# A tuned attention kernel: GroupNorm applied as centred output or as gain and shift, and the expert matmuls in pairs or in fours

### Which function is being tuned?

```python
q, k, v = proj(Wq, bq), proj(Wk, bk), proj(Wv, bv)          # heads of 8
attn = softmax(einsum('bhnd,bhmd->bhnm', q, k) * scale)
out = einsum('bhnm,bhmd->bhnd', attn, v) @ Wo.T + bo         # (2, 1024, 64)
og = out.reshape(b, 8, 8, h, w)                              # groups of 8 channels
og = (og - mean(og)) * rsqrt(var(og) + 1e-5)
x = og * gn_w + gn_b + x                                     # called t1 in the kernel
t = tokens(x)
t = t + linear_attention(ln(t))                              # 4 layers of 8 heads
t = t + moe(ln(t))                                           # softmax router, top 2 of 8 experts
```

### What does the change do?

In the GroupNorm, the mean with the output bias is formed on DVE, and one matmul gives its negative group average. DVE, not ACT, forms the deviation's square and adds it to the variance ahead of the second matmul. The matmuls that subtracted the mean in PSUM are gone. Gain and shift are applied instead: ACT writes gain * y + shift for columns 0 to 511 and DVE adds x; for columns 512 to 1023 DVE adds the shift to x first and then takes gain * y plus that. The addition of gn_b to all of x, and the making of a matrix on GpSimd, are gone. Two groups of keep-warm matmuls change from 8 and 2 to 10 and 7, and one of 22 is added ahead of the centring. In the expert stage PE takes the experts in fours, with four broadcasts between them.

```diff
@@ -127,7 +127,7 @@
         rb_sb = sb("rb_sb", [P, E])
         consts_sb = sb("consts_sb", [P, 6, P])
         eye2_sb = sb("eye2_sb", [P, C])
-        ident, centre, neg_avg, avg, off_avg, ident_n = (consts_sb[:, i, :] for i in range(6))
+        ident, centre, neg_avg, avg, diag_mask, ident_n = (consts_sb[:, i, :] for i in range(6))
         weight_sb = sb("weight_sb", [P, E])
         cbf_sb = sb("cbf_sb", [P, 1 + E // 2, P], BF16)
         ident_bf = cbf_sb[:, 0, :]
@@ -162,14 +162,14 @@
         res = spare_q[:, 4 * N:5 * N]
         scaled = spare_q[:, 5 * N:5 * N + SCALED * NH].rearrange("p (i n) -> p i n", n=NH)
         spare = probs[:].rearrange("p u j n -> p (u j n)").rearrange("p (a n) -> p a n", n=N)
-        t1, z_t, t2 = (spare[:, i, :] for i in range(1, 4))
+        aff, t1, z_t, t2 = (spare[:, i, :] for i in range(4))
         gate_copy = spare[:, 4, :].rearrange("p (i n) -> p i n", n=NH)
         z, sq = (spare[:, i, :].rearrange("p (t c) -> p t c", c=P) for i in (6, 7))
         attn_t = sb("attn_t", [P, N])
         fill = attn_t[0:SPLIT, :].rearrange("p (v n) -> p v n", v=2)
         bn = sb("bn", [P, N // QB, 6])
         mv = sb("mv", [P, 2])
-        neg_mean, off_sq, grstd, gain = (sb(n, [P, 1]) for n in ("neg_mean", "off_sq", "grstd", "gain"))
+        neg_mean, mean_b, diff, dev, grstd, gain, shift = (sb(n, [P, 1]) for n in ("neg_mean", "mean_b", "diff", "dev", "grstd", "gain", "shift"))
         ssq = sb("ssq", [P, TT * B])
         rstd = sb("rstd", [P, TT * B])
         var_eps = sb("var_eps", [P, TT * B])
@@ -205,8 +205,8 @@
             "warm w_rep_zero in_x0 in_x1 in_w in_cols in_eye in_wqk1 in_v in_c in_bv idle_ready eye_rep_ready tops_zero marks_ready w_rep_ready  fill_ready padded in_fill "
             "eps_ready attn_t_by_act share_ready halves_zero in_gates maxima_done small_full rep_cols_ready rep_full rep_act rep_dve rep_pool first_row_in ident_r_ready v_out parts0 parts0_in parts1 in_rest zeroed_v v_ready qk_full v_full "
             "slot_full slot_free st_full st_done rden_ready normed last_full last_normed attn_t_full attn_t_copied pv_done o_copied out_written pool_chain max_split "
-            "dve_chain proj_full crw_full crw_ready mean_ready off_full mean_full neg_mean_ready off_sq_ready var_full centred off_avg_ready "
-            "x_shifted t1_ready cen1_full sq1_ready z_ready gram0_full zt_full zt_ready gv_full gv_act gv_dve "
+            "dve_chain proj_full crw_full crw_ready mean_ready mean_full dev_ready var_full "
+            "aff_ready affine_done t1_ready cen1_full sq1_ready z_ready gram0_full zt_full zt_ready gv_full gv_act gv_dve "
             "m_full w_ready u_full u_ready tt_full tt_ready gram_full gram_ready attn2_full t2_ready cen2_full sq2_ready "
             "y_ready yt_full yt_ready logits_read delta_ready exp2_ready gate_zeroed gate_split gt_full "
             "gt0_ready var_ready root_ready rstd_ready gt1_ready gb_full gb_copied scaled_dve scaled_pool moe_done out_done expb_split").split()
@@ -705,30 +705,13 @@
             nc.tensor.matmul(psum[:, 6, 0:B * E], centre, rw_sb[:], start=True, stop=True).then_inc(S["crw_full"], 1)
-            def column(bank, left, right, start, stop):
-                return nc.tensor.matmul(psum[:, bank, 0:1], left, right, start=start, stop=stop, skip_group_check=True)
-
-            def subtract_mean(i):
-
-                first, end = PIECES[i]
-                n = (end - first) * P
-                nc.tensor.matmul(psum[:, PROJ_BANKS[i], 0:n], ident, neg_mean[:].broadcast_to([P, n]),
-                                 start=False, stop=True, skip_group_check=True).then_inc(S["centred"], 1)
-
-            pe.wait_ge(S["off_avg_ready"], 1)
-            for bank in (4, 0):
-                column(bank, off_avg, cols_sb[:, 1:2], True, False)
-            keep_warm(8, PV_BANK)
+            keep_warm(10, PV_BANK)
             pe.wait_ge(S["mean_ready"], 1)
-            column(4, off_avg, mv[:, 0:1], False, True).then_inc(S["off_full"], 1)
-            column(0, neg_avg, mv[:, 0:1], False, True).then_inc(S["mean_full"], 1)
-            column(5, avg, mv[:, 1:2], True, False)
-            keep_warm(2, PV_BANK)
-            pe.wait_ge(S["off_sq_ready"], 1)
-            column(5, avg, off_sq[:], False, True).then_inc(S["var_full"], 1)
-            pe.wait_ge(S["neg_mean_ready"], 1)
-            for i in (1, 2, 0):
-                subtract_mean(i)
+            nc.tensor.matmul(psum[:, 4, 0:1], neg_avg, mean_b[:], start=True, stop=True).then_inc(S["mean_full"], 1)
+            keep_warm(7, PV_BANK)
+            pe.wait_ge(S["dev_ready"], 1)
+            nc.tensor.matmul(psum[:, 5, 0:1], avg, dev[:], start=True, stop=True).then_inc(S["var_full"], 1)
+            keep_warm(22, PV_BANK)
             for n, i in enumerate(LN1_ORDER):
                 pe.wait_ge(S["t1_ready"], n + 1)
@@ -883,12 +866,19 @@
             broadcasts(0, 4)
             expert_bias(0)
-            broadcasts(4, SCALED)
-            for first in range(0, len(MOE), B):
-                if first == len(MOE) // 2:
-                    expert_bias(1)
-                experts(first)
-                broadcasts(first + SCALED, min(first + SCALED + B, len(MOE)))
+            broadcasts(4, 6)
+            experts(0)
+            experts(2)
+            broadcasts(6, 10)
+            experts(4)
+            experts(6)
+            broadcasts(10, 14)
+            expert_bias(1)
+            experts(8)
+            experts(10)
+            broadcasts(14, 16)
+            experts(12)
+            experts(14)
         @block.gpsimd
         def _(pool):
@@ -999,9 +989,6 @@
                     if hf == HALVES - 1:
                         pad(1)
                 if blk == 11:
-                    pool.wait_ge(S["in_eye"], 16)
-                    pool.wait_ge(S["in_rest"], 16 * IN_REST)
-                    nc.gpsimd.tensor_tensor(off_avg, ident, neg_avg, ALU.add).then_inc(S["off_avg_ready"], 1)
                     pool.wait_ge(S["in_gates"], 16 * IN_GATES)
                     split(expb_sb[:], [expb_part[:, s, :] for s in range(3)], expb_rest[:], "expb_split")
             for blk in range(len(BLOCKS) - NORM_LAG, LAST):
@@ -1104,12 +1091,13 @@
                 act.wait_ge(S["var_ready"], i)
                 nc.scalar.activation(root[:, 0:n], ssq[:, 0:n], ACT.Sqrt, bias=eps_col[:], scale=1.0 / C).then_inc(S["root_ready"], 1)
-            act.wait_ge(S["off_full"], 1)
-            nc.scalar.activation(off_sq[:], psum[:, 4, 0:1], ACT.Square).then_inc(S["off_sq_ready"], 1)
             act.wait_ge(S["eps_ready"], 1)
             act.wait_ge(S["var_full"], 1)
             nc.scalar.activation(root[:, 0:1], psum[:, 5, 0:1], ACT.Sqrt, bias=eps_col[:]).then_inc(S["root_ready"], 1)
+            act.wait_ge(S["aff_ready"], 1)
+            nc.scalar.activation(aff[:, 0:NH], psum[:, PROJ_BANKS[0], :], ACT.Identity,
+                                 bias=shift[:], scale=gain[:]).then_inc(S["affine_done"], 1)
             for n, i in enumerate(LN1_ORDER):
                 act.wait_ge(S["cen1_full"], n + 1)
                 nc.scalar.activation(sq[:, QUARTER * i:QUARTER * (i + 1), :],
@@ -1231,11 +1219,6 @@
                     V.tensor_tensor(negmax[:, i, :], half_max[:, i, 0, :], half_max[:, i, 1, :], ALU.min).then_inc(S["maxima_done"], 1)
                 if v % TT == NORM_AFTER and blk >= NORM_LAG:
                     denominators(blk - NORM_LAG)
-            dve.wait_ge(S["rep_full"], len(CHUNKS))
-            dve.wait_ge(S["qk_full"], HALVES)
-            dve.wait_ge(S["v_full"], 2)
-            dve.wait_ge(S["st_full"], st_index["qk", 1, 0] + 1)
-            V.tensor_scalar(x_sb[:], x_sb[:], cols_sb[:, 3:4], None, ALU.add).then_inc(S["x_shifted"], 1)
             for blk in range(len(BLOCKS) - NORM_LAG, LAST):
                 denominators(blk)
@@ -1269,9 +1252,14 @@
             link(statistics(2))
-            V.bn_aggr(mv[:], bn[:].rearrange("p a b -> p (a b)")).then_inc(S["mean_ready"], 1)
+            link(V.bn_aggr(mv[:], bn[:].rearrange("p a b -> p (a b)")))
+            V.tensor_tensor(mean_b[:], mv[:, 0:1], cols_sb[:, 1:2], ALU.add).then_inc(S["mean_ready"], 1)
             dve.wait_ge(S["mean_full"], 1)
-            V.tensor_copy(neg_mean[:], psum[:, 0, 0:1]).then_inc(S["neg_mean_ready"], 1)
+            dve.wait_ge(S["mean_ready"], 1)
+            link(V.tensor_tensor(diff[:], psum[:, 4, 0:1], mean_b[:], ALU.add))
+            V.scalar_tensor_tensor(out=dev[:], in0=diff[:], scalar=diff[:], in1=mv[:, 1:2], op0=ALU.mult,
+                                   op1=ALU.add).then_inc(S["dev_ready"], 1)
+            link(V.tensor_tensor(neg_mean[:], psum[:, 4, 0:1], cols_sb[:, 1:2], ALU.add))
             def reciprocal_root(i, variance, scale, out, n):
@@ -1294,13 +1282,23 @@
             link(reciprocal_root(0, psum[:, 5, 0:1], 1.0, grstd[:], 1))
             link(V.tensor_tensor(gain[:], grstd[:], cols_sb[:, 2:3], ALU.mult))
```

(22 more changed lines are left out.)

### What did one profiled run look like?

One profiled execution on the slowest core, in us unless ns is written; L12 is line 12 of the kernel. 1 busy time (PEld: TensorE's weight loads), 2 busy tenths in 40 slices (PEclk: granted clock), 3 DMA queues, 4 the chain that ended last, 5 costly groups with the idle time before them and its releaser, 6 DMA issues.

```text
span 247.9 us, 6318 instructions
## 1 busy us (share of the span) xinstructions
PE 235.2 (95%) x2394; PEld 129.3 (52%) x2395; DVE 198.4 (80%) x428; ACT 175.8 (71%) x364; POOL 47.2 (19%) x85
## 2 busy tenths in 40 slices
PE   7999999999999999999999999998899898789894
PEld 6355454555555555555555555554344775558421
DVE  2899788999999999999999999999101583249873
ACT  2635649998998899988989889898698222228710
POOL 6974089110010100100104001010100000000250
PEclk9999999999999999999999999999799999999999
DMA  5014400252033030360300000000000000000002
GB/s 138 0 63 170 116 4 0 56 203 66 12 83 82 9 89 24 83 206 4 101 1 3 1 3 2 4 5 0 4 0 4 0 0 3 0 3 0 4 0 85
DMA packets 6102, 10.10 MB, mean 41 GB/s; under 512 B 2240, under 2 KB 3840, under 8 KB 5944
## 3 DMA queue, kind: packets, MB, share of 16 engines
q1 hardware_dynamic: 6072, 9.70, 13.2%
HBM read 6.84 MB, written 2.62 MB: 38 GB/s over the span
## 4 chain that ended last, share of the span: by engine, by line
PE 83%; DVE 9%; ACT 3%; issue 2%; DMA 1%; POOL 0%; DVEq 0%; SPq 0%; ACTq 0%
PE psum L580 25%; PE psum L485 18%; PE psum L519 16%; DVE half_max L1227 4%; PE psum L873 3%; PE psum L550 2%; PE psum L449 1%; PE psum L782 1%; DMA wqk_sb<-in_wqk 1%; PE psum L543 1%; PE psum L537 1%; PE psum L461 1%; PE psum L618 1%; PE psum L772 1%; PE psum L761 1%
## 5 line engine op out<-in xcount | busy, mean ns | idle before, releaser
L1227 DVE TENSOR_REDUCE half_max<-psum 128x1 f32<-128x512 f32 x256 | 157.4, 681 | 4.2 <-PE psum L485 3.3
L1066 ACT ACTIVATE probs<-psum 128x512 f32<-128x512 f32 x228 | 120.2, 604 | 13.8 <-PE psum L519 11.2
L485 PE MATMUL psum<-kop,qop 64*128 64x512 f32 x256 | 87.5, 440 | 0.3 <-DVE kop L1207 0.2
L519 PE MATMUL psum<-qop,kop 64*128 64x512 f32 x256 | 84.2, 445 | 0.5 <-ACT qop L1071 0.4
L580 PE MATMUL psum<-probs,v_aug 128*32 128x256 f32 (+1 forms) x1296 | 73.7, 344 | 0.5 <-ACT o_sb L1055 0.5
L519 PEld LDWEIGHTS psum<-qop,kop 64*128 64x128 f32 x256 | 39.8, 186 | 20.5 <-ACT probs L1066 9.7
L580 PEld LDWEIGHTS psum<-probs,v_aug 128*32 128x32 f32 x1296 | 32.7, 110 | 33.5 <-issue 21.7
L485 PEld LDWEIGHTS psum<-kop,qop 64*128 64x128 f32 x256 | 40.7, 184 | 17.6 <-DVE half_max L1227 8.0
L951 POOL TENSOR_TENSOR attn<-o_tok,rden 128x64 f32<-128x64 f32 x15 | 4.4, 295 | 102.9 <-DVE rden L1216 69.4
L1062 ACT ACTIVATE probs<-psum 128x1024 f32<-128x1024 f32 x14 | 13.6, 1031 | 1.9 <-PE psum L519 1.8
L1216 DVE RECIPROCAL rden<-o_tok 128x8 f32<-128x8 f32 x15 | 2.9, 195 | 13.8 <-ACT o_tok L1085 13.8
(11 more groups left out here) (186 smaller groups left out, 196.7 us busy)
## 6 DMA issues: line engine op xcount, KB each, us to landing
parts_scratch<-early SPq DMA_DIRECT2D x4, 512.0 KB, 3.2
qop<-parts_scratch SPq DMA_DIRECT2D x28, 64.0 KB
vt_sb<-in_vt SPq DMA_DIRECT2D x1, 1024.0 KB, 4.8
kop<-parts_scratch SPq DMA_DIRECT2D x14, 64.0 KB
kop<-parts_scratch SPq DMA_DIRECT2D x28, 32.0 KB
x_sb<-in_x SPq DMA_DIRECT2D x2, 256.0 KB, 3.1
q_pair<-in_q_pairs SPq DMA_DIRECT2D x1, 512.0 KB, 3.5
qop<-max_row SPq DMA_DIRECT2D x28, 4.0 KB
```

Of the source, the lines that this page charges most:

```text
L485: last = nc.tensor.matmul(psum[:, m % MAX_BANKS, :], qop[at, b * PP + pp, qh * NH + t * P:qh * NH + (t + 1) * P], kop[at, b * PP + pp, c * ...
L519: last = nc.tensor.matmul(psum[:, bank, :], kop[at, b * PP + pp, mt * P:(mt + 1) * P], qop[at, b * PP + pp, qh * NH:(qh + 1) * NH], start= ...
L1066: last = nc.scalar.activation(probs[:, n % P_RING, h, :], psum[:, bank, :], ACT.Exp, scale=SCALE)
L1227: V.tensor_reduce(half_max[:, i, c, h * HT + t:h * HT + t + 1], psum[:, m % MAX_BANKS, :], AX_X, ALU.max, negate=True).then_inc(S["slot_fr ...
```

### How long did it take before?

| what | before |
|---|---|
| median of 3 runs (lowest, highest) | 250.48 us (249.69, 255.89) |
| the profiled execution's own time | 249.69 us |
| its span | 247.9 us |
| PE busy | 235.2 us (95%) |
| DVE busy | 198.4 us (80%) |
| ACT busy | 175.8 us (71%) |
| POOL busy | 47.2 us (19%) |
| chain that ended last, by engine | PE 83%, DVE 9%, ACT 3%, issue 2% |
| core's mean granted PE clock | 0.991 of full |

### What happened to the run time?

The kernel now needs 0.61% more time.

| what | before | changed |
|---|---|---|
| median of 22 runs (lowest, highest) | 249.91 us (249.57, 403.91) | 251.89 us (249.90, 253.88) |
| ratio, with 95% interval | | 1.0061 (1.0040 to 1.0082) |
| the profiled execution's own time | 249.69 us | 251.00 us |
| its span | 247.9 us | 249.2 us |
| PE busy | 235.2 us | 236.1 us (95%) |

The account below looks back on a forecast made before the run. The chain was taken to run through GroupNorm and expert stage, where PE has little idle time. GroupNorm +0.7 us and expert stage +0.8 us gave +1.5 us on about 250.2 us: 251.7 us, range 250.5 to 253.3 us.

Parts of the forecast that it names:

- the order of the expert matmuls: Expert stage: same PE work in fours, products on DVE and POOL start later, PE waits twice, together +0.8 us.
- one wait of 0.3 us for GpSimd: Expert stage: PE waits once for POOL's last product, 0.3 us.
- one at the end for VectorE: End of expert stage: PE waits for DVE's last product, its broadcast just ahead of the last two pairs; no separate size.
- The GroupNorm: GroupNorm chain up to the centring: 0.1 + 0.2 + 0.4 = +0.7 us.
- Up to the root: GroupNorm before the root: no gain, seven keep-warm matmuls hold the second matmul, perhaps 0.1 us longer.
- The addition of the shift to half of x: GroupNorm, ahead of the first t1: a new DVE step of about 0.4 us, half of the whole's 0.75 us.
- The shift: GroupNorm, behind the gain and ahead of the first t1: a new step of about 0.2 us.
- The centring only starts later: End of the GroupNorm chain: the centring, 2.05 us on PE, is the slower partner and only starts later.
- the subtracting matmuls: GroupNorm: they ran beside the root and the refinement, so their removal gives nothing back.
- its removal frees nothing: Addition to all of x, 0.75 us: done off the chain, so taking it out saves no time.
- The way to the other side: Expert stage: PE's waits drop its clock to half, 10 us grow by some 6 us, to 257.5 us; chance slower 0.04.

Follow-up runs that it names:

- the long one of 257.07 us: The kernel before with only the expert order of the change; median 252.72 us beside 250.64 us, ratio 1.0063 (1.0028 to 1.0097).

### Why was the prediction right in its total and wrong in one step?

The total was right: forecast +1.5 us and 251.7 us in a range of 250.5 to 253.3 us, measured 251.89 us and a ratio of 1.0061 (1.0040 to 1.0082), which on the 249.91 us of before is +1.5 us (1.0 to 2.0). One step of it was false, and two terms were off in size. That the total came out so well is partly luck: in the profiled executions the expert stage cost 0.26 us more than forecast, and attention ended 0.44 us sooner where nothing was forecast.

**The main cause is the order of the expert matmuls, and that was forecast too small.** The kernel before with the new expert order alone had a ratio of 1.0063 (1.0028 to 1.0097), and the change without it 1.0001 (0.9967 to 1.0036). In the trace the expert stage, from the first broadcast of gates to the last additions, takes 13.20 us in place of 12.14 us: +1.06 us, where I said +0.8 us. The mechanism was the forecast one. TensorE's work is the same, but the broadcasts of the gates stand behind two pairs of expert matmuls, so VectorE and GpSimd begin their products later, and TensorE waits for them. The forecast named one wait of 0.3 us for GpSimd (printed 0.24 us, worth 0.41 us from start to start) and one at the end for VectorE (printed 0.46 us, worth 0.63 us), and missed one printed as 0.24 us in the middle. With only the last two broadcasts moved ahead of one pair of experts the stage took 12.09 us and the kernel's ratio to before was 0.9959 (0.9923 to 0.9995). The wait in the middle stayed there and the other two were gone. That shows that the late broadcasts are the cause, and that the last pair of them carries it. The kernel's time fell by more than the 1.11 us of its stage (ratio 0.9959 against 1.0061, about 2.5 us); the rest is not explained.

**The GroupNorm was forecast at +0.7 us and cost 0.75 us from the aggregate of the statistics to the centring** (4.60 us against 3.85 us). The terms differ a little. Up to the root I expected 0.1 us more, as seven matmuls without use stand ahead of the second small one, and got 0.09 us less (1.89 against 1.98 us). The square that ScalarE no longer takes is a likely reason; no run isolates it. From the root to the gain it is 0.07 us more, which I had not forecast. The addition of the shift to half of x was forecast at 0.4 us and costs 0.51 us: without it the distance fell from 4.60 to 4.09 us. Half of the 0.75 us of the full-width addition was too low: 512 columns took 0.49 us, so that part of it does not shrink with the columns. The shift was forecast at 0.2 us and costs 0.26 us (from the gain to the first product of t1 it is 0.45 us without the addition, against 0.19 us before). The centring only starts later, as said, at 2.05 us both times, and the subtracting matmuls that fell away gave nothing back.

**The false step: "its removal frees nothing".** I took the addition of gn_b to all of x (0.75 us on VectorE, in the last block of attention) to be off the chain, as VectorE had nothing else to do there. But a GpSimd cast of eight columns ran beside it, and TensorE stood idle for that cast's result. The cast took 0.75 us beside the addition and 0.19 us without it, and TensorE's next matmul started 0.55 us sooner after the maxima that are cast. Putting the addition back brought the 0.75 us back; putting it behind GpSimd's two instructions brought 0.19 us. The Trainium skill, "SBUF — State Buffer", section "Who interferes with whom", has the rule: VectorE in a mode with two ports, which a tensor_scalar from SBUF to SBUF can enter, holds the port pair that it shares with GpSimd for the whole instruction, and the other "fully blocks". The trace agrees: the cast ended at 174.34 us, 0.05 us after the addition (173.54 + 0.75); in which mode the addition ran, no run here shows directly. In the two profiled executions 0.44 us of this had reached the GroupNorm's aggregate. It may be why the GroupNorm part of the change, alone, comes out at a ratio of 1.0001, though it lost 0.75 us in its own stage. That is not shown: the interval of 0.9967 to 1.0036 holds the 0.75 us too, and in the profiled execution of that kernel only 0.13 us had arrived (from the maxima to the aggregate 21.97 us, against 22.10 us before and 21.68 us with the whole change). How much of the 0.55 us arrives on average is not settled.

**The way to the other side did not come.** As the strongest way to a much longer time, of 257.5 us, I had named that TensorE's waits in the new order would drop its clock to the half level through the expert stage. (251.7 us and the 6 us given for it are 257.7.) TensorE's granted clock stayed at 1.00 from 190 us to the last additions' start, so the waits of a quarter to half a microsecond did not drop it.

### What carries over to other kernels?

Where one engine feeds others that feed it back, ask of each reordering which instruction the last product waits for; two short matmuls issued one group too late cost 1.1 us here, and moving them alone gave all of it back. An operation off the chain is free only if it holds up nothing on the chain: look for a neighbour on GpSimd whose record is longer than its kin (0.75 us beside 0.19 us) before calling its removal worthless. Judge such changes stage by stage, by the distance between two instructions, since unlike the medians of whole runs these repeat: from the aggregate to the centring it was 4.60 to 4.62 us in five profiled executions with the new GroupNorm, and the expert stage took 13.20 us in all five with the new order as it stands.

### What did the runs show of the hardware?

A wait of TensorE costs more than the idle time that is printed before it. A pair of expert matmuls without a wait starts 0.91 us after the pair before it, though a pair alone is printed as 1.08 us. So a wait printed as 0.46 us moved the next start by 0.63 us, and one printed as 0.24 us by 0.41 us. The Trainium skill, "Perfetto Trace Analysis", section "Tensor Engine Instruction (MATMUL, LD_WEIGHTS)", says that the end of a matmul in the profile is estimated and not observed; these rows agree, in that the printed end of one pair lies 0.17 us behind the start of the next.

The same code ahead of the change ended at different times: the last block's maxima were ready at 173.34 to 174.35 us in seven profiled executions of kernels that until then differ by one GpSimd instruction at most (in the eighth, the long one of 257.07 us, at 180.63 us). That is a spread of 1.0 us, larger than the 0.55 us looked for. In each of these seven executions TensorE also ran at the half level, 1.2 GHz, for a while after it had been idle at the end of attention. These are the windows of the changed kernel (window, length, busy us of PE, PEld, DVE, ACT and POOL, granted clock, DMA share, GB/s):

```profile
172.00:174.00 2.00, 0.78 (x14) 0.27 (x6) 1.47 (x4) 1.73 (x3) 0.35 (x2) 1.00 0.00 0
174.00:176.00 2.00, 1.90 (x15) 0.87 (x15) 0.00 (x0) 1.42 (x3) 0.04 (x1) 0.80 0.00 1
176.00:178.00 2.00, 1.96 (x19) 0.93 (x21) 0.00 (x0) 1.98 (x3) 0.00 (x0) 0.50 0.01 3
178.00:180.00 2.00, 2.00 (x28) 0.92 (x24) 0.00 (x0) 0.19 (x1) 0.00 (x0) 0.85 0.03 8
```

TensorE was busy for only 0.78 of the first 2 us, and the fall comes after it, when it is busy again. The clock in 178 to 180 us was 0.82 before and 0.85 here, but 0.59, 0.50 and 0.50 in the executions of the GroupNorm part alone, of the addition put back, and of the addition put behind the split. The half level covers other work in each of them, which may be why what the cast gave back did not arrive evenly; no run isolated it.
